# An adaLN transformer block: decoding behind the mask product, and the last second-norm transposes behind the output projections

## The diff under test

Five things are moved; no arithmetic is changed.

- VectorE: the decoded values of a unit (`pre_values`) and a part of a modulation sum go from before the mask product (`pr`) to behind it and the next `lo1`.
- GpSimd: the sums of that unit (`pre_sums`) go from before the rstd and state operations of the slot to behind them. ScalarE rounds them (`pre_hi`) behind query/key tiles 3 and 5 instead of 0 and 1.
- TensorE: the transposes of chunk 13 (`ln2`) go behind the output projection of chunk 14, those of chunk 14 from inside the first half unit to behind the projection of chunk 15.
- ScalarE: the rounding of chunk 13 goes from slot 15 into the first half unit, the modulation of chunk 14 behind the first GELU, and its rounding into the second half unit.
- VectorE: the low part of chunk 14 (`lo2`) goes behind the second half unit's products.

```diff
--- before.py
+++ after.py
@@ -518,8 +518,6 @@
                     pre_lo(pre - 1)
                 if n > 1:
                     token_sums(n - 2)
-                if odd and 0 <= pre < GU:
-                    pre_sums(pre)
                 if n == 1:
                     ln1_rstd(5)
                 if 0 < n < NCH - 5:
@@ -532,6 +530,8 @@
                         TT(wo_hl[:, 1, k, :], wo_in[:, k, :], wo_hl[:, 0, k, :], ALU.subtract).then_inc(wo_lo, 1)
                 if n > 0:
                     ln2_rstd(n - 1)
+                if odd and 0 <= pre < GU:
+                    pre_sums(pre)
                 if n == 0:
                     add_bias(1)
                 elif n % 2 == 0 and n // 2 + 1 < NU:
@@ -743,7 +743,7 @@
                     act.wait_ge(Sc_done, n + 1)
                     nc.scalar.copy(kv[:, :], B[5][:, 0:KT * HD]).then_inc(kv_done, 1)
                 att_hi(n)
-                if n > 1:
+                if 1 < n < NCH - 1:
                     hi2(n - 2)
                 if n == 4:
                     mod_rows(1)
@@ -754,8 +754,8 @@
                 if n < NCH - 2:
                     for i in (range(0, 6), range(6, 8))[n % 2]:
                         qk_out(n // 2 + 1, i)
-                        if odd and 0 <= pre < GU and i < 2:
-                            pre_hi(pre, i)
+                        if odd and 0 <= pre < GU and i in (3, 5):
+                            pre_hi(pre, (i - 3) // 2)
                         if n == 0 and i < 2:
                             for k in (2 * i, 2 * i + 1):
                                 act.wait_ge(wo_f, k + 1)
@@ -851,7 +851,7 @@
                         unit_hi(*unit, 0)
                     w_save(s)
                     if start:
-                        modulate2(NCH - 2)
+                        hi2(NCH - 3)
                     v_out2(s)
                     if unit:
                         unit_hi(*unit, 1)
@@ -863,7 +863,7 @@
                         down_v(t - 1, not (first and j == 2))
                     gelu(s, not start)
                     if start:
-                        hi2(NCH - 2)
+                        modulate2(NCH - 2)
                     else:
                         down_save(t - 1)
                     unit = None
@@ -882,6 +882,7 @@
                     v_out2(s + 1)
                     if start:
                         modulate2(NCH - 1)
+                        hi2(NCH - 2)
                     if not end:
                         zs_hi_out(s, 0)
                     if not start:
@@ -1134,16 +1135,16 @@
                     decayed_k(n)
                 if n == 2:
                     columns(1)
-                elif n == 4:
-                    mod_sum(5, range(2, KT))
-                elif n > PRE_SLOT and n % 2 == 0:
-                    pre_values(pre)
                 dve.wait_ge(sc_mm, n + 1)
                 if n == 0:
                     dve.wait_ge(mask_done, R)
                 V.tensor_tensor(pr[:, :], low_banks, mask[:, :], ALU.mult).then_inc(pr_done, 1)
                 if n + 3 < NCH:
                     lo1(n + 3)
+                if n == 4:
+                    mod_sum(5, range(2, KT))
+                elif n > PRE_SLOT and n % 2 == 0:
+                    pre_values(pre)
                 if n == NCH - 1:
                     lo2(n - 3)
                 if n == 0:
@@ -1316,8 +1317,6 @@
                     if not start:
                         x_add_rest(t - 1, (row - 1) % NT)
                     z_lo(s, 0, last_z_pieces if end else z_pieces)
-                    if start:
-                        lo2(NCH - 2)
                     if j == 0 and not first:
                         k += unit(c, UNITS - 1, base, k)
                     elif j in (2, 4) and not last:
@@ -1328,6 +1327,8 @@
                     if not end:
                         zs_lo_out(s, 0)
                         k += z_sums(s + 1, base, k)
+                    if start:
+                        lo2(NCH - 2)
                     if not start and not end:
                         x_add_w(t - 1, (row - 1) % NT)
                 return k
@@ -1532,7 +1533,7 @@
                 scores(n)
                 if n == 2:
                     pe.wait_ge(col_done, 2)
-                if n in (2, NCH - 1):
+                if n == 2:
                     ln2(n - 2)
                 if n > 0:
                     if n == 1:
@@ -1542,6 +1543,8 @@
                     else:
                         pe.wait_ge(x1_done, n - 1)
                     out_proj(n - 1)
+                if n == NCH - 1:
+                    ln2(n - 2)
                 if n == 0:
                     pe.wait_ge(mod_row, 1)
                 read_state(n)
@@ -1630,8 +1633,6 @@
                 if not start:
                     pe.wait_ge(z_done, s * 2)
                 product(3, par, t, a, S1, T1, start=True).then_inc(m5_mm, 1)
-                if isinstance(s, int) and s == 0:
-                    ln2(NCH - 2)
                 pe.wait_ge(q_copied, s + 1)
                 product(1, par, t, a, S2, T2).then_inc(m6_mm, 1)
                 if isinstance(s, int) and s == 1:
@@ -1653,6 +1654,7 @@
                 gate_up(j, 0, j // 2, j % 2, start=(j == 0))
                 if j == 0:
                     out_proj(NCH - 1)
+                    ln2(NCH - 2)
                 elif j == 1:
                     pe.wait_ge(x1_done, NCH)
                     pe.wait_ge(hm_done[1], NCH)
```

## The computation

```python
mod = (_silu(L0_c) @ L0_wmod).reshape(1, 6, 1, -1)
sa, ca, ga, sb, cb, gb = (mod[:, i] for i in range(6))      # ga, gb kept away from zero
h = _layernorm(x) * (1 + ca) + sa                           # x: 1 x 2048 x 512, float32
q, k, v = split_heads(h @ Wqkv + bqkv)                      # 16 heads of 32
# linear attention with a decay for each head: a masked product inside a chunk, a state across chunks
x = x + ga * (attn(q, k, v) @ Wout + bout)
h = _layernorm(x) * (1 + cb) + sb
gate, up = h @ Wg.T, h @ Wu.T                               # 4096 wide, weights decoded from 4-bit codes and scales
x = x + gb * ((gelu_tanh(gate) * up) @ Wd.T)
```

## The kernel as it stood

| | before |
|---|---|
| median of 3 runs | 1166.85 us |
| the profiled execution's own time | 1169.3 us |
| its span | 1167.5 us |
| PE busy | 1141.9 us (98%) |
| DVE busy | 948.1 us (81%) |
| ACT busy | 622.6 us (53%) |
| POOL busy | 431.0 us (37%) |
| mean granted TensorE clock | 0.997 |

### Profiler output for the unedited kernel

One profiled execution on the slowest core, in us unless ns is written; L12 is line 12 of the kernel. 1 busy time (PEld: TensorE's weight loads), 2 busy tenths in 40 slices (PEclk: granted clock), 3 DMA queues, 4 the chain that ended last, 5 costly groups with the idle time before them and its releaser, 6 DMA issues.

```text
span 1167.5 us, 29418 instructions
## 1 busy us (share of the span) xinstructions
PE 1141.9 (98%) x11800; PEld 974.7 (83%) x11800; DVE 948.1 (81%) x1544; ACT 622.6 (53%) x1192; POOL 431.0 (37%) x486
## 2 busy tenths in 40 slices
PE   5999999998999999999999999999999999999998
PEld 4776777766888888888888888888888888888887
DVE  8888888777987897889779887978797889779654
ACT  7545555545645555555445545555454555555442
POOL 1533355555424352344224432524243335235000
PEclk9999999999999999999999999999999999999999
DMA  9611122251001010011001110101010011000011
GB/s 352 208 20 34 42 69 70 70 173 42 19 19 37 28 47 18 19 37 37 18 20 38 36 36 19 37 19 36 20 38 27 27 37 37 18 19 1 18 56 73
DMA packets 28384, 57.60 MB, mean 49 GB/s; under 512 B 2160, under 2 KB 4208, under 8 KB 28016
## 3 DMA queue, kind: packets, MB, share of 16 engines
q1 hardware_dynamic: 26096, 51.93, 13.1%
q0 software_dynamic: 2176, 4.19, 2.1%
HBM read 44.06 MB, written 7.86 MB: 44 GB/s over the span
## 4 chain that ended last, share of the span: by engine, by line
PE 92%; DVE 4%; ACT 1%; issue 1%; POOL 0%; ACTq 0%; DVEq 0%
PE banks L1580 49%; PE banks L1591 24%; PE banks L1382 5%; PE banks L1383 5%; PE banks L1384 5%; DVE mp L1144 1%; PE banks L1508 1%; PE banks L1374 1%; PE banks L1687 1%; PE banks L1499 1%; PE banks L1487 1%; PE banks L1369 0%; PE banks L1460 0%; DVE stage L947 0%; DVE h L1067 0%
## 5 line engine op out<-in xcount | busy, mean ns | idle before, releaser
L1580 PE MATMUL banks<-h,wb 128*128 (+1 forms) x2688 | 299.1, 273 | 2.3 <-ACT banks L805 1.8
L1580 PE MATMUL banks<-h,wa 128*128 (+1 forms) x2688 | 300.7, 273 | 0.0
L1580 PEld LDWEIGHTS banks<-h,wb 128*128 128x128 f16 x2688 | 262.4, 98 | 34.0 <-ACT banks L805 2.4
L1580 PEld LDWEIGHTS banks<-h,wa 128*128 128x128 f16 x2688 | 263.5, 98 | 32.1
L1253 DVE SCALAR_TENSOR_TENSOR mp<-mp,banks 128x512 f32<-128x512 f32 x128 | 84.7, 687 | 52.1 <-ACT mp L829 49.2
L1212 DVE SCALAR_TENSOR_TENSOR xs<-banks,xs 128x512 f32<-128x512 f32 (+1 forms) x124 | 98.6, 816 | 1.6 <-PE banks L1591 1.5
L1382 PE MATMUL banks<-wa 128*128 128x256 f16 (+1 forms) x320 | 95.4, 298 | 2.1 <-DVE wa L1103 2.1
L1383 PE MATMUL banks<-wa 128*128 128x256 f16 (+1 forms) x320 | 95.4, 298 | 0.0
L1384 PE MATMUL banks<-wa 128*128 128x256 f16 (+1 forms) x320 | 95.3, 298 | 0.0
L448 POOL TENSOR_TENSOR ht<-ht 128x256 f32<-128x256 f32 x28 | 20.4, 729 | 201.2 <-DVE ht L1067 201.2
L1591 PE MATMUL banks<-ht,dec 128*128 128x256 f16 x480 | 91.6, 273 | 0.0
(11 more groups left out here) (200 smaller groups left out, 2216.0 us busy)
## 6 DMA issues: line engine op xcount, KB each, us to landing
stage<-codes SPq DMA_DIRECT2D x48, 256.0 KB
stage<-scales SPq DMA_DIRECT2D x48, 256.0 KB
h<-wmod SPq DMA_DIRECT2D x6, 1024.0 KB, 12.7
xs<-x SPq DMA_DIRECT2D x8, 512.0 KB, 12.9
xs<-wa POOLq DMA_DIRECT2D x8, 512.0 KB, 5.4
out<-xs SPq DMA_DIRECT2D x16, 256.0 KB, 2.4
wa<-w SPq DMA_DIRECT2D x2, 1792.0 KB, 8.1
h<-wqkv SPq DMA_DIRECT2D x3, 1024.0 KB, 14.2
```

The lines of the kernel that those rows point to most:

```text
L1580: ins = T_.matmul(out_, w[ws], h[hs], start=start and m == 0 and th == 0 and k == 0, stop=False, skip_group_check=True)
```

## Expected

TensorE, busy 98% of the span, was taken to bound the kernel. Slots -1.6 us plus handover 0.8 to 2.5 us gave -0.8 to +0.9 us, no change: 1166.9 us, range 1163.5 to 1169.8.

## Measured

The kernel needs nearly the same time, 0.34% more.

| | before | after |
|---|---|---|
| median (8 runs each) | 1166.74 us | 1171.47 us |
| range | 1164.94 to 1169.43 us | 1169.02 to 1173.14 us |
| the profiled execution's own time | 1169.3 us | 1170.33 us |
| its span | 1167.5 us | 1168.5 us |
| mean granted clock, profiled execution | 0.997 | 0.997 |

After over before is 1.0034, 95% interval 1.0022 to 1.0047: the kernel is about 4 us slower. The two profiled executions differ by only 1.0 us.

What follows compares the result with a forecast made beforehand.

Steps and rivals of the forecast that it cites:

- all 1.6 us of its waits in the slots: In five even attention slots, TensorE's waits for the first-norm correction behind the mask product were to go, gaining 1.6 us.
- the two waits for normalised rows at the handover: At the handover, TensorE's two waits, 3.2 us in all, were to go as transposes of chunks 13 and 14 move.
- the second half unit then waits for the GELU product: At the handover, TensorE would be ready near 283 us, but the half unit would start near 285.
- the modulation behind GELU delays chunk 15's rows: Chunk 14's modulation on ScalarE until about 286 us; GpSimd's work for chunk 15 ends near 291.8 instead of 290.4.
- TensorE idles 3 to 4 us: At the handover, TensorE reaches chunk 15's transposes by 289 us and idles 3 to 4 us for their rows.
- the transposes start 0.8 us later than before: Chunk 15's transposes at the handover were to begin near 292.4 us instead of 291.6.
- the handover costs 0.8 us, or 2.5 us: Loss expected where attention slots end: 0.8 us, or 2.5 us if TensorE's idle before chunk 15's transposes lowers the clock.
- the clock's term: Low clock behind TensorE's idle at the handover, sized at 1.7 us as behind the earlier wait.
- The sum: Slots and handover together: -1.6 + 0.8 to 2.5, that is -0.8 to +0.9 us, called no change.
- The strongest way to slower: Both new idle stretches lower the clock and ScalarE's order delays chunk 15 by another 2 us: 1170.6 us.

## Afterwards

### Why the prediction was wrong

The kernel takes 1171.47 us instead of 1166.74, and the loss is made at the handover, where the attention slots end and the first products of the feed-forward stage begin. The main cause: the transposes of chunk 15 wait 3.5 us for normalised rows, and TensorE runs at half clock for about 6 us behind that wait. (Before, it waited 3.2 us there in two pieces, 1.1 and 2.1 us, with a shorter stretch at half clock behind the second in part of the runs.) The rows are late because the modulation of chunk 14 was put behind GELU on ScalarE, and on GpSimd the root of chunk 15's variance stands behind the token sums which need that modulation, and behind 3 us of weight sums. With the whole change in place but the weight sums and the root put ahead of those token sums, the kernel takes 1164.09 us instead of 1171.47: the wait is gone and the clock stays full.

Step by step. The prediction was 1166.9 us, no change, and the ratio measured is 1.0034 (1.0022 to 1.0047).

- That TensorE gets back all 1.6 us of its waits in the slots: wrong, and one of the two steps that failed. The old waits did go, but waits of another kind, for the split of query/key tiles, rose from 0.5 to 2.2 us in all. I had reasoned that ScalarE has idle gaps behind tiles 3 and 5, and did not work out when GpSimd would deliver. In slot 6 the decoded values were ready at 137.7 us, token sums, roots and state operations took GpSimd until 141.1, and its four weight sums took 4.1 us (141.1 to 145.2 us; before, 140.2 to 143.3). ScalarE's rounding then started at 145.27 us, behind a wait of 0.68 us. Tiles 4 and 5 came behind it, and TensorE waited 0.55 us for the split of the last tile. With only the moves in the slots the kernel measured 1.0001 (0.9989 to 1.0014) of before, and from slot 4 to slot 14 the whole change gained 0.2 us. With the same moves and both roundings behind tile 5 it measured 0.9977, and its trace had 1.8 us less between slots 4 and 14. So the 1.6 us were there to be had, and the place of one rounding lost them.
- That the two waits for normalised rows at the handover go, and the second half unit then waits for the GELU product: right. That half unit started 5.8 us earlier by the clock of the trace (281.91 and 287.70 us), of which slot 14's earlier start is 2.75 us, after a wait of 1.34 us where about 2 were expected.
- That the modulation behind GELU delays chunk 15's rows, TensorE idles 3 to 4 us, and the transposes start 0.8 us later than before: right. The wait was 3.50 us, and measured from slot 14's key transposes they start at 34.93 us instead of 34.31, 0.6 us later.
- That the handover costs 0.8 us, or 2.5 us if that wait lowers the clock as the earlier one did: the mechanism was right and the clock's term mis-sized, the other step that failed. The clock was low for about 6 us once TensorE worked again, and cost 2.5 us in 48 products (7.86 instead of 5.40 us) and 0.5 us in the transposes (1.13 instead of 0.64). That is 3.0 us, where I had taken 1.7 us from the shorter stretch of before. The handover lost 3.5 us by the traces; with only the moves at the handover the kernel measured 1.0032 (1.0019 to 1.0046) of before, 3.7 us.
- The sum also took too firmly that the kernel before always pays for a low clock there. Its profile had 1.7 us of it behind the wait of 2.13 us, and the 0.8 us were counted from that profile. The kernel with only the slots' moves and both roundings behind tile 5 had the same wait of 2.13 us and no low clock behind it, and of 29 runs of before 11 had a mean clock of 1.000. Of the 20 runs with the new handover (the whole change, or its moves alone) none had more than 0.998, so none was free of a low clock. Two of them were profiled, and both had it behind the wait of 3.5 us; that every run had it there is likely but not shown.

The sum was -1.6 + 0.8 to 2.5; the traces give -0.2 + 3.5. The strongest way to slower that the prediction named gave 1170.6 us, near the measured time, but for another reason in part: it had both new idle stretches lower the clock and chunk 15 come another 2 us late. Only the longer stretch did lower it, and that further delay did not come. Slower had been given a chance of 0.08.

### What to carry to other kernels

When work is moved later in one engine's list, follow each consumer in its own list up to the engine that sets the end: an operation with its inputs ready (here the root for chunk 15) may stand behind one whose input has just become late, and moving it ahead then cost nothing here. An idle gap on the consumer is only of use if the producer delivers before it; work out that time from rows, as I did not for ScalarE's rounding. A long wait of TensorE is to be priced with the half-clock stretch behind it, which here nearly doubled the cost of a wait of 3.5 us, and one profile doesn't tell whether a shorter wait always brings it. Two single profiles should be compared stage by stage, and times at the same mean clock: the two spans here differed by 1.0 us, the medians by 4.7.

### What the runs showed of the hardware

- The same wait of 2.13 us before the same transposes was followed by the half clock in the profiles of the kernel before (60 products in 8.38 us) and of the kernel with only the slots' moves (granted clock 0.50 from 278 to 280 us in both). It was not in that of the kernel with these moves and both roundings behind tile 5 (6.71 us). A wait of 1.34 us was followed by none (36 products in 4.09 us), and both profiled waits of 3.5 us by a low clock of about 6 us.
- A second low stretch, in slot 2 from 72 to 77 us, was in four of the six profiles (granted clock 0.66) and not in two (1.00), with TensorE's work there the same: it comes soon behind 16 products of one column, 1.83 us, which the two profiles without it have as well. It costs about 1.7 us. With the 1.7 us of the handover (8.38 instead of 6.71 us), an estimate from the profiles, these stretches make most of the 5 us between the fastest and the slowest run of before: its runs at a mean clock of 1.000 took 1165.0 to 1165.7 us, those at 0.997 took 1168.6 to 1170.0. Why all six runs of the kernel with GpSimd's changed list had a mean clock of 1.000 stays open.
- GpSimd's weight sums took 1.55 us for the first and 1.02 for the third beside VectorE's work in slot 6 of the kernel after, and 0.73 us each before. The Trainium skill ("SBUF — State Buffer", Who interferes with whom) says that a VectorE instruction with two SBUF inputs contends with a GpSimd instruction that reads SBUF. The first sum agrees with that: a VectorE instruction of 1.08 us whose inputs both lie in SBUF (L999) ran beside it, from 140.97 us. The third ran beside a VectorE instruction with one tensor input (L986, 143.31 us). No run here separates either from other causes.
